# First two norms' fp32 outputs and one low half moved from GpSimd to VectorE, with new orders on all engines

## What was changed

VectorE writes `x1` and `x2` of both graphs in place of GpSimd, with the same four operations of 128x128 each. For graph 1, VectorE makes the low half of the input `x` in one operation (scale and subtract) where GpSimd took two, and `x_and_bias` of graph 1 no longer waits for it. The waits that crossed from one engine to the other are gone or have become waits on VectorE's own step. On every queue the order of the stages is new; no stage is added or left out on TensorE, ScalarE and the DMA queue. The loads, and GpSimd:

```diff
             run([
-                (at_load, 0, 0), (edges_load, 0), (edges_load, 1), (x_load, 0), (consts_load,), (at_load, 0, 1),
-                (at_load, 0, 2), (at_load, 0, 3), (w_rel_load,), (w_gcn_load,), (bias_rows_load,), (at_load, 1, 0),
-                (a_load, 0), (x_load, 1), (rel_b_load,), (a_load, 1), (at_load, 1, 1), (w_back_load, 0),
+                (edges_load, 0), (edges_load, 1), (at_load, 0, 0), (x_load, 0), (consts_load,), (at_load, 0, 1),
+                (at_load, 0, 2), (at_load, 0, 3), (a_load, 0), (at_load, 1, 0), (w_gcn_load,), (x_load, 1),
+                (w_rel_load,), (bias_rows_load,), (w_back_load, 0), (a_load, 1), (rel_b_load,), (at_load, 1, 1),
                 (w_back_load, 1), (w_back_load, 2), (store, 0, 0), (store, 0, 1), (store, 1, 0), (store, 1, 1)])
             sp.wait_ge(s["stored"], 2 * 16 * GRAPHS)
...
-            def x_scaled_last():
-
-                last = graph[GRAPHS - 1]
-                pool.wait_ge(x_loaded[GRAPHS - 1], 16)
-                x_scaled_at.append(step(p.tensor_scalar(last.x_bias, last.x_in, SX, None, ALU.mult)))
-
-            def x_lo_last():
-                last = graph[GRAPHS - 1]
-                pool.wait_ge(s["x_hi_done"], GRAPHS)
-                pool.wait_ge(pool_step, x_scaled_at[0])
-                lo_part(last.x[1], last.x_bias, last.x[0]).then_inc(x_lo_done[GRAPHS - 1], 1)
...
-            def normalize(b, k, dst, src, some):
-                for t in some:
-                    ins = p.tensor_scalar(dst[:, t], src[:, t], b.rstd[k][:, t:t + 1], b.shift[k][:, t:t + 1],
-                                          ALU.mult, ALU.add)
-                return ins
-
-            def x1(g):
-                b = graph[g]
-                pool.wait_ge(s["x1_norm_done"], g + 1)
-                normalize(b, 0, b.x1, b.y1, range(T)).then_inc(s["x1_done"], 1)
-
-            def x2(g):
-                b = graph[g]
-                pool.wait_ge(s["x2_norm_done"], g + 1)
-                normalize(b, 1, b.x2, b.y2, range(T)).then_inc(s["x2_done"], 1)
...
             def x_and_bias(g):
-                if g == GRAPHS - 1:
-                    pool.wait_ge(x_lo_done[g], 1)
                 pool.wait_ge(x_loaded[g], 16)
                 pool.wait_ge(s["rel_b_loaded"], 16)
                 nc.gpsimd.tensor_tensor(graph[g].x_bias, graph[g].x_in, rel_b, ALU.add).then_inc(s["x_bias_done"], 1)
...
             run([
-                (constants,), (idents,), (vectors,), (gcn_fold,), (x_scaled_last,), (x_lo_last,), (x_and_bias, 0),
-                (gin_diagonal,), (norm_power, 0, 0), (x1, 0), (w_gcn_lo,), (weights_lo, 3), (x_and_bias, 1),
-                (norm_power, 1, 0), (x1, 1), (sums_of_taps, 0), (weights_lo, 4), (weights_lo, 5), (x2, 0),
-                (sums_of_taps, 1), (weights_lo, 6), (hidden_lo_first, 0), (x2, 1), (hidden_lo_first, 1),
-                (features, 0), (h1_lo, 0), (h1_sum, 0), (h1_sum_lo, 0), (features, 1), (h1_sum, 1), (h1_lo, 1),
-                (x3T_and_shift, 0), (kernel_lo, 0, 0), (kernel_lo, 0, 1), (kernel_lo, 0, 2), (kernel_lo, 0, 3),
-                (h1_sum_lo, 1), (x3T_and_shift, 1), (kernel_lo, 1, 0), (kernel_lo, 1, 1), (kernel_lo, 1, 2),
-                (kernel_lo, 1, 3)])
+                (constants,), (idents,), (vectors,), (gin_diagonal,), (x_and_bias, 0), (gcn_fold,), (x_and_bias, 1),
+                (w_gcn_lo,), (norm_power, 0, 0), (norm_power, 1, 0), (weights_lo, 3), (weights_lo, 4),
+                (weights_lo, 5), (sums_of_taps, 0), (weights_lo, 6), (sums_of_taps, 1), (hidden_lo_first, 0),
+                (hidden_lo_first, 1), (h1_sum, 0), (h1_lo, 0), (features, 0), (h1_sum_lo, 0), (x3T_and_shift, 0),
+                (features, 1), (h1_sum, 1), (x3T_and_shift, 1), (h1_lo, 1), (kernel_lo, 0, 0), (kernel_lo, 0, 1),
+                (h1_sum_lo, 1), (kernel_lo, 0, 2), (kernel_lo, 0, 3), (kernel_lo, 1, 0), (kernel_lo, 1, 1),
+                (kernel_lo, 1, 2), (kernel_lo, 1, 3)])
```

On VectorE the new stages, and the order up to the hidden layer of the third block:

```diff
+            def x_lo_last():
+                last = graph[GRAPHS - 1]
+                dve.wait_ge(s["x_hi_done"], GRAPHS)
+                lo_from(last.x[1], last.x_in, last.x[0], SX).then_inc(x_lo_done[GRAPHS - 1], 1)
...
+            def x1(g):
+                b = graph[g]
+                dve.wait_ge(s["x1_norm_done"], g + 1)
+                x1_at[g] = step(normalize(b, 0, b.x1, b.y1, range(T)))
+
             def x1_lo(g):
                 b = graph[g]
                 dve.wait_ge(s["x1_hi_done"], T * (g + 1))
-                dve.wait_ge(s["x1_done"], g + 1)
+                dve.wait_ge(dve_step, x1_at[g])
                 v.tensor_tensor(b.x1_pair[1], b.x1, b.x1_pair[0], ALU.subtract).then_inc(s["x1_lo_done"], 1)
...
             def skip_sum(g):
                 b = graph[g]
-                dve.wait_ge(s["x1_done"], g + 1)
                 dve.wait_ge(s["g1_done"], 2 * g + 2)
                 dve.wait_ge(s["g1_hi_done"], 2 * g + 2)
...
+            def x2(g):
+                b = graph[g]
+                dve.wait_ge(s["x2_norm_done"], g + 1)
+                normalize(b, 1, b.x2, b.y2, range(T)).then_inc(s["x2_done"], 1)
...
             def y3(g):
                 b = graph[g]
-                dve.wait_ge(s["x2_done"], g + 1)
                 dve.wait_ge(s["gin_psum"], g + 1)
                 norm_at[g, 2] = step(v.scalar_tensor_tensor(out=b.y3, in0=tiles(b.bank[3]), scalar=DOWN,
                                                             in1=b.x2, op0=ALU.mult, op1=ALU.add))
...
             run([
-                (zero_products,), (at_lo, 0, 0), (edge_product,), (x_lo_first,), (zero_biases,), (at_lo, 0, 1),
-                (xT_copy, 0), (at_lo, 0, 2), (relation_rows_hi,), (at_lo, 0, 3), (a_lo_first, 0), (relation_ranks,),
-                (a_lo_first, 1), (a_lo_first, 2), (sum_cols, 0), (a_lo_first, 3), (w_rel_lo,), (at_lo, 1, 0),
-                (ax_lo, 0), (atx_lo, 0), (a_lo_last, 0), (relation_max, 0, 0), (shift_rows,), (relation_max, 0, 1),
-                (relation_max, 0, 2), (a_lo_last, 1), (relation_sum_first, 0), (sum_cols, 1), (at_lo, 1, 1),
-                (xT_copy, 1), (relation_max, 0, 3), (relation_sum_last, 0), (norm_variance, 0, 0), (atx_lo, 1),
-                (ax_lo, 1), (w_back_lo, 0), (relation_max, 1, 0), (x1_lo, 0), (bias_ranks,), (relation_max, 1, 1),
-                (p1_lo, 0), (relation_max, 1, 2), (relation_sum_first, 1), (g1_lo, 0), (relation_max, 1, 3),
-                (relation_sum_last, 1), (norm_variance, 1, 0), (skip_sum, 0), (p2_lo, 0), (x1_lo, 1), (y2_sum, 0, 0),
...
+                (zero_products,), (edge_product,), (at_lo, 0, 0), (zero_biases,), (x_lo_first,), (at_lo, 0, 1),
+                (xT_copy, 0), (relation_rows_hi,), (at_lo, 0, 2), (a_lo_first, 0), (at_lo, 0, 3), (a_lo_first, 1),
+                (relation_ranks,), (a_lo_first, 2), (a_lo_first, 3), (at_lo, 1, 0), (sum_cols, 0), (x_lo_last,),
+                (a_lo_last, 0), (w_rel_lo,), (atx_lo, 0), (ax_lo, 0), (xT_copy, 1), (shift_rows,),
+                (relation_max, 0, 0), (a_lo_last, 1), (relation_max, 0, 1), (at_lo, 1, 1), (relation_max, 0, 2),
+                (sum_cols, 1), (relation_sum_first, 0), (atx_lo, 1), (ax_lo, 1), (relation_max, 0, 3),
+                (relation_sum_last, 0), (norm_variance, 0, 0), (relation_max, 1, 0), (relation_max, 1, 1), (x1, 0),
+                (relation_max, 1, 2), (x1_lo, 0), (relation_sum_first, 1), (bias_ranks,), (relation_max, 1, 3),
+                (p1_lo, 0), (relation_sum_last, 1), (norm_variance, 1, 0), (g1_lo, 0), (x1, 1), (skip_sum, 0),
+                (x1_lo, 1), (p2_lo, 0), (y2_sum, 0, 0), (y2_sum, 0, 1), (y2_stats, 0, 1), (p1_lo, 1),
+                (y2_stats, 0, 0), (norm_variance, 0, 1), (norm_root, 0, 1, 0), (norm_root, 0, 1, 1),
+                (norm_root, 0, 1, 2), (norm_root, 0, 1, 3), (norm_root, 0, 1, 4), (norm_root, 0, 1, 5), (g1_lo, 1),
+                (norm_root, 0, 1, 6), (norm_root, 0, 1, 7), (skip_sum, 1), (x2, 0), (x2_lo, 0), (p2_lo, 1),
...
```

TensorE, the order up to the second block:

```diff
             run([
-                (warm_up, 4), (warm_up, 4), (warm_up, 2), (warm_up, 2), (warm_up, 2), (edge_terms,),
-                (transpose_x, 0), (adjacency_x, 0, 0), (adjacency_x, 0, 1), (adjacency_x, 0, 2), (transpose_a, 0),
-                (transpose_a, 1), (transpose_a, 2), (adjacency_x, 0, 3), (adjacency_x_lo, 0, 0), (transpose_a, 3),
-                (adjacencyT_x, 0, 0), (adjacency_x_lo, 0, 1), (adjacencyT_x, 0, 1), (adjacencyT_x, 0, 2),
-                (adjacency_x_lo, 0, 2), (adjacency_x_lo, 0, 3), (adjacencyT_x, 0, 3), (adjacencyT_x_lo, 0, 0),
-                (sums, 0), (adjacencyT_x_lo, 0, 1), (adjacencyT_x_lo, 0, 2), (adjacencyT_x_lo, 0, 3),
-                (shift_products,), (warm_late, 2), (relations, 0, 0), (relations, 0, 1), (adjacencyT_x, 1, 0),
-                (relations, 0, 2), (adjacency_x, 1, 0), (adjacencyT_x_lo, 1, 0), (adjacencyT_x, 1, 1),
+                (warm_up, 4), (warm_up, 4), (warm_up, 2), (edge_terms,), (adjacency_x, 0, 0), (warm_up, 2),
```

(120 more changed lines are left out.)

30 lines of the change are left out of this document (removed).

## The computation

```python
x = layernorm(x + relations(x, adj))  # max over 7 relations: adj, adj^T, shifts and identity, each times x @ W_r
x = layernorm(x + gcn(x, adj))        # bn, lrelu(adj @ (h @ w1) + b1), bn, lrelu(adj @ (. @ w2) + b2), + skip product
x = layernorm(x + gin(x, adj))        # relu(((1 + eps) x + adj @ x) @ W1 + b1) @ W2 + b2
x = layernorm(x + last(x))            # conv1d (1 and 17 taps) | exp(-distance) @ msg, both into a GRU cell
```

## Baseline

| | |
|---|---|
| time, median of 3 runs | 129.32 us (128.99 to 130.81) |
| profiled execution, its own time | 129.33 us |
| span of its slowest core | 127.5 us (cores 126.0 to 127.5) |
| TensorE (PE) busy | 111.2 us, 87% of the span |
| VectorE (DVE) busy | 92.2 us, 72% |
| ScalarE (ACT) busy | 77.9 us, 61% |
| GpSimd (POOL) busy | 63.8 us, 50% |
| chain that ended last, by engine | PE 37%, DVE 21%, POOL 19%, ACT 8%, issue 6%, DMA 4% |

### One profiled run, no edit

One profiled execution on the slowest core, in us unless ns is written; L12 is line 12 of the kernel. 1 busy time (PEld: TensorE's weight loads), 2 busy tenths in 40 slices (PEclk: granted clock), 3 DMA queues, 4 the chain that ended last, 5 costly groups with the idle time before them and its releaser, 6 DMA issues.

```text
span 127.5 us, 2319 instructions; the slowest of 8 cores (126.0 to 127.5 us)
## 1 busy us (share of the span) xinstructions
PE 111.2 (87%) x770; PEld 67.5 (53%) x770; DVE 92.2 (72%) x255; ACT 77.9 (61%) x175; POOL 63.8 (50%) x121
## 2 busy tenths in 40 slices
PE   6999999999799987999667999899999898999410
PEld 2337556664457643546344479666875553469200
DVE  0549997999877974848999926825449683998991
ACT  4249969704785738491755792379993286374361
POOL 8079707910659057877052068605999957200000
PEclk9996899999999999999999999999999999999985
DMA  3799899930000000000000000000000000000014
GB/s 100 130 280 287 275 290 321 348 120 0 3 3 5 0 0 0 0 0 5 0 0 0 0 0 5 3 0 0 5 0 0 0 0 5 0 0 0 0 30 134
DMA packets 4990, 7.49 MB, mean 59 GB/s; under 512 B 482, under 2 KB 2786, under 8 KB 4852
## 3 DMA queue, kind: packets, MB, share of 16 engines
q1 hardware_dynamic: 4980, 7.36, 19.1%
HBM read 6.83 MB, written 0.52 MB: 58 GB/s over the span
## 4 chain that ended last, share of the span: by engine, by line
PE 37%; DVE 21%; POOL 19%; ACT 8%; issue 6%; DMA 4%; SPq 2%; DVEq 0%; POOLq 0%
PE psum L1369 14%; DMA at_in<-in_adjT_dram 4%; POOL a_lo L417 4%; POOL row L591 3%; DVE stats L1028 3%; PE psum L1447 3%; PE psum L1364 2%; PE psum L1406 2%; POOL h_lo L417 2%; PE psum L1365 2%; DVE pair_lo L1161 2%; POOL w_lo L417 2%; PE psum L1359 2%; PE psum L1360 2%; POOL row L502 2%
## 5 line engine op out<-in xcount | busy, mean ns | idle before, releaser
L1364 PE MATMUL psum<-h_hi,w_hi 128*128 128x256 f16 (+1 forms) x52 | 11.8, 274 | 0.0
L1365 PE MATMUL psum<-h_hi,w_lo 128*128 128x256 f16 (+1 forms) x52 | 11.7, 272 | 0.0
L417 POOL TENSOR_TENSOR a_lo<-a_in,a_hi 128x512 f16<-128x512 f32 x8 | 9.5, 1212 | 2.3 <-ACT a_hi L632 2.3
L1359 PE MATMUL psum<-at_hi,pair_hi 128*128 128x512 f16 x24 | 9.1, 380 | 1.5 <-ACT pair_hi L726 1.2
L1369 PE MATMUL psum<-at_hi,pair_lo 128*128 128x512 f16 x32 | 9.2, 379 | 0.2 <-DVE pair_lo L1116 0.2
L1092 DVE TENSOR_REDUCE row<-psum 128x128 f32<-128x896 f32 x8 | 8.7, 1082 | 0.7 <-PE psum L1369 0.7
L1360 PE MATMUL psum<-at_lo,pair_hi 128*128 128x512 f16 x24 | 9.1, 379 | 0.0
L502 POOL TENSOR_SCALAR row<-row,rstd,shift 128x128 f32<-128x128 f32 x16 | 7.3, 470 | 2.7 <-DVE shift L1067 2.4
L929 DVE SCALAR_TENSOR_TENSOR at_lo<-at_in,at_hi 128x512 f16<-128x512 f32 (+1 forms) x6 | 5.2, 872 | 4.3 <-ACT at_hi L636 4.3
L726 ACT ACTIVATE pair_hi<-row,shift,rstd 128x128 f16<-128x128 f32 x16 | 6.6, 482 | 2.6 <-DVE shift L1067 1.4
L632 ACT ACTIVATE pair<-psum 128x256 f16<-128x256 f32 (+1 forms) x10 | 3.9, 424 | 6.8 <-PE psum L1369 6.7
(11 more groups left out here) (262 smaller groups left out, 368.0 us busy)
## 6 DMA issues: line engine op xcount, KB each, us to landing
w_raw<-in_weights_dram SPq DMA_DIRECT2D x1, 1088.0 KB, 12.3
at_in<-in_adjT_dram SPq DMA_DIRECT2D x4, 256.0 KB, 5.5
at_in<-in_adjT_dram SPq DMA_DIRECT2D x2, 512.0 KB, 7.8
a_in<-in_adj_dram SPq DMA_DIRECT2D x2, 512.0 KB, 7.9
w_raw<-in_weights_dram SPq DMA_DIRECT2D x1, 642.0 KB, 11.0
row<-in_x_dram SPq DMA_DIRECT2D x2, 256.0 KB, 6.5
out_dram<-row SPq DMA_DIRECT2D x4, 128.0 KB, 2.2
w_raw<-in_weights_dram SPq DMA_DIRECT2D x1, 448.0 KB, 6.7
```

Source lines behind the costliest of these rows:

```text
L417: return nc.gpsimd.tensor_tensor(dst, src, hi, ALU.subtract)
L1359: nc.tensor.matmul(dst, hi, other[0], start=start, stop=False)
L1364: nc.tensor.matmul(dst, weights[0], hi, start=start, stop=False)
L1365: nc.tensor.matmul(dst, weights[1], hi, start=False, stop=False)
```

## A guess before measuring

The prediction took TensorE to bound the kernel, with only its idle time to be won. Its terms, 0.8 + 0.4 + 0.8 - 0.3 = 1.7 us, gave 127.6 us, with a range of 125.0 to 130.3 us.

## Measured

The kernel now needs 1.5% less time.

The changed kernel takes 127.53 us (median of 4 runs) against 129.57 us for the kernel before beside it: ratio 0.9851, 95% interval 0.981 to 0.9892. The profiled execution took 127.36 us, with a span of 125.5 us on its slowest core (cores 123.9 to 125.5), where that of before took 129.33 and 127.5 us. One of the four runs, 141.8 us, had one die at a lower clock; such runs count in no ratio of this document.

A forecast was written before the change was run, and what follows sets the result against it.

The forecast's parts named there:

- TensorE bounds the kernel and only its idle time can be won: Whole kernel: TensorE busy 111.2 of 127.5 us; only its 16.3 us idle can be won, since the number of matmuls stays.
- The second norm of graph 0 gives 0.8 us through the move to VectorE: Second norm, graph 0: GpSimd's row came late, subtraction behind it took 1.69 us against 0.6 later; some 1.1 us, 0.8 kept.
- The new orders fill 0.8 of the 3.0 us of TensorE's idle time between 60 and 70 us: 60 to 70 us, where both graphs wait on the second and third norms: new orders should win 0.8 of 3.0 us.
- two terms of 0.8 us: Graph 0's second norm, 0.8 us, and idle time filled by the new orders between 60 and 70 us, 0.8 us.
- GpSimd's shifted row ahead of the low halves of the distance kernel gives 0.4 us: At 99.6 us: x3T_and_shift ahead of eight kernel_lo should no longer end a chain with the 2.64 us row; 0.4 us.
- VectorE's 5.5 us more work costs 0.3 us: VectorE takes on sixteen operations of about 342 ns, 5.5 us, mostly put into its waits; a cost of 0.3 us.
- The way to the other side: relation maxima later, 131.5 us: Relation weights load behind graph 1's adjacency, delaying VectorE's eight maxima; two maxima's delay gives 131.5 us; slower by over 2%: 0.11.
- The tail stays: Last 10.5 us, the last graph's gates and norm: TensorE's 7.7 us of idle time there stays.
- the term of 0.4 us: GpSimd, 99.6 us: x3T_and_shift put ahead of the eight kernel_lo, counted as a gain of 0.4 us.

## Looking back

### Why the time was forecast right and most of its reasons were not

The forecast was 127.6 us, 1.7 us less than before; measured were 127.53 us and a ratio of 0.9851 (0.981 to 0.9892). The main cause is the new orders. With them alone, and every move left out, the ratio was 0.9885 (0.981 to 0.996); with the moves alone the kernel was slower (1.0146). The largest part that could be traced is GpSimd's order in the last block, from the end of the third block to the last statistics: with that order alone changed in the kernel before, it took 129.24 us against 130.26 (ratio 0.993, 0.9889 to 0.997), and the last block fell from 36.11 to 35.14 us. With the last block's new orders on all four engines the ratio was 0.9909 (0.9866 to 0.9952) and the block took 34.80 us, as in the changed kernel (34.77 us). GpSimd's row for the conv sums of graph 1 had stood behind four low halves of the distance kernel; VectorE, in order, waited for it until 102.3 us, and TensorE in turn 0.58 us for a low half. The row was also slow itself: 2.64 us beside two weight low halves of VectorE, where it takes 1.57 us with none beside it.

These gains do not simply add up. With its last block put back to the old orders the changed kernel took 127.94 us (ratio 0.9805, 0.972 to 0.989), and the last block 35.33 us. The early new orders had already taken one of those weight low halves (0.95 us) out of that block; the row then took 1.86 us, and TensorE's wait for the low half behind it was gone. No run moves that weight low half alone, so that its part in this is argued from the traces.

- **TensorE bounds the kernel and only its idle time can be won.** Right as to the bound: it is busy 110.0 of 125.5 us after, and its share of the last chain rose from 37% to 63%. But busy time is not fixed by the number of matmuls. That number stayed (770), and of the 2.0 us 1.2 are busy time and 0.8 idle time. In the first 20 us, the loading stage, it is busy 16.19 us instead of 18.55; behind them its idle time fell from 14.87 to 11.66 us.
- **The second norm of graph 0 gives 0.8 us through the move to VectorE.** This step failed. VectorE now writes the row in 1.10 us and the subtraction behind it takes 0.69 instead of 1.69 us, so VectorE won what was forecast. But TensorE, which bounds the kernel, had waited for that low half for only 0.16 us (timeline of the kernel before):

```profile
58.92 0.40 PE L1369 MATMUL psum<-diagonal_hi,pair_lo 128*128 128x128 f16 x4 [0.16 <-DVE pair_lo L1161]
```

In the changed kernel it takes the same low half at 59.00 us without a wait. From this norm's variance to the sum of the third block (y3) of graph 0 it is 12.36 instead of 13.14 us, but only because the variance came 0.79 us later (53.61 instead of 52.82 us); y3 starts at 65.97 us, after 65.96 before. The timeline of the changed kernel around it:

```profile
56.74 1.10 DVE L1049 TENSOR_SCALAR row<-row,rstd,shift 128x128 f32<-128x128 f32 x4
57.95 0.69 DVE L1144 TENSOR_TENSOR pair_lo<-row,pair_hi 128x512 f16<-128x512 f32 x1
...
65.97 0.69 DVE L1161 SCALAR_TENSOR_TENSOR row<-psum,row 128x512 f32<-128x512 f32 x1
66.57 1.10 DVE L1049 TENSOR_SCALAR row<-row,rstd,shift 128x128 f32<-128x128 f32 x4
...
71.13 0.60 DVE L1049 TENSOR_SCALAR row<-row,rstd,shift 128x128 f32<-128x128 f32 x2
```

- **The new orders fill 0.8 of the 3.0 us of TensorE's idle time between 60 and 70 us.** This step failed. That stretch shows 0.65 us less, but the next one takes it back: between 60 and 80 us the idle time rose from 3.14 to 3.53 us. It is the new orders that do this, not the moves. The fp32 row of x2 of graph 1, 1.10 us, does stand on VectorE in the middle of the third norm's chain now, and from y3 of graph 0 to the normalized rows of x3 it is 5.16 us (65.97 to 71.13) instead of 4.20 (65.96 to 70.16). But with the new orders alone, where GpSimd still writes that row and the same stretch is 4.63 us, TensorE's idle time was the same, 3.56 us:

```profile
60.00:80.00 20.00, 16.44 (x157) 10.77 (x158) 16.31 (x55) 14.37 (x30) 9.68 (x11) 1.00 0.01 2
```

In both new kernels TensorE takes the hidden layer of graph 1 ahead of the transposes of x3 of graph 0, and waits 0.7 us there for a high half of ScalarE (at 71.06 us in the changed kernel); in the old order the transposes filled that time. From the first norm of graph 1 to the end of the third block the changed kernel is 0.06 us faster (39.36 against 39.42 us), in place of the two terms of 0.8 us.
- **GpSimd's shifted row ahead of the low halves of the distance kernel gives 0.4 us.** The mechanism was right and its size too small. It was priced by TensorE's idle time beside that row; the row also held VectorE's queue and, through it, TensorE, which waits at 106.4 us for a low half. Together with the rest of GpSimd's new order for that block it gave 0.97 us, and with the new orders of all engines the block gained 1.34.
- **VectorE's 5.5 us more work costs 0.3 us.** Mis-sized where the old order is kept. The load itself was put too high: the 5.5 us are sixteen operations at 342 ns, but four in a row take 1.10 us, and VectorE's busy time rose by 4.3 us. What it costs was put too low there: the moves alone made the kernel slower, 132.07 against 130.39 us (ratio 1.0146, 1.0063 to 1.023): 1.7 us. With its two rows gone GpSimd came to its tap sums earlier and held up two VectorE operations of the second norm, one of them a low half for which TensorE then waited 1.3 us. The new orders alone gave 0.9885 (0.981 to 0.996). The product of the two ratios would be 1.003; both together measured 0.9851. So the moves cost in the old order and show no cost in the new one, and the two parts of the change cannot be judged apart. Whether the moves are worth anything in the new order is not settled by the times (0.9885 and 0.9851 overlap). The traces show two things that speak for it: with graph 1's input still split by GpSimd in two operations, TensorE waits 1.32 us for that low half at 23.4 us; and from the first norm of graph 1 to the end of the third block it takes 39.61 us instead of 39.36.
- **The way to the other side: relation maxima later, 131.5 us.** Half of it came true. The first maximum starts at 25.87 instead of 22.22 us and graph 0's first norm 3.69 us later. It was TensorE's order and not the load: TensorE is busy without a gap from 20 to 32 us, and its first relation product stands at 24.15 instead of 19.87 us. It cost nothing, because TensorE did graph 1's adjacency products in the meantime: graph 1's first norm comes at 45.16 us, no later than the 45.47 of before, and TensorE's idle time between 32 and 50 us fell from 1.92 to 0.52 us. A delay of one graph is no delay of the kernel while the other graph fills the engine.
- **The tail stays.** Nearly right: from the last statistics to the end of the span it is 6.2 us after 6.5.

That the total came out right is thus luck in good part: two terms of 0.8 us were not in the end time, and the term of 0.4 us was worth over twice that. Against a gain of 2.0 us in the traces stand 1.34 in the last block, 0.06 in the second and third, 0.3 in the tail, and 0.31 ahead of the first norm of graph 1, where two traces of the same code differ by 0.7.

### What to carry to other kernels

Price a late row by everything that stands behind it in the in-order queues, not by the idle time beside it: a consumer on a second engine that stands first in its queue passes the wait on to operations that don't need the row. Look also at what stands beside the row: with two low halves of VectorE at the same time it took 2.64 us instead of 1.57, and with the larger of them gone 1.86 us. A saving on an engine that feeds TensorE is worth no more than TensorE's own wait there: 1.0 us saved on VectorE removed a wait of 0.16 us. When work moves to another engine, the order of every engine has to be laid anew: the same moves cost 1.5% in the old order and nothing that could be measured in the new one, and two engines' new orders against the old ones of the other two cost 5.1%. In a kernel that interleaves two independent problems, compare the later of the two at each stage; the earlier one may slip by microseconds for nothing.
